# The counts of a bit search added up by a single-pass product of whole numbers in place of a two-pass one

**Trace summary.** One profiled execution on the slowest core, in us unless ns is written; L12 is line 12 of the kernel. 1 busy time (PEld: TensorE's weight loads), 2 busy tenths in 40 slices (PEclk: granted clock), 3 DMA queues, 4 the chain that ended last, 5 costly groups with the idle time before them and its releaser, 6 DMA issues. The chain is left out here.

```text
span 1979.6 us, 26734 instructions
## 1 busy us (share of the span) xinstructions
PE 1586.2 (80%) x9845; PEld 921.8 (47%) x9867; DVE 1378.5 (70%) x1719; ACT 1228.8 (62%) x2290; POOL 536.0 (27%) x368
## 2 busy tenths in 40 slices
PE   5655889898886329799668888888887769999997
PEld 2222444444434214498333333333332348888886
DVE  4885998989864563375588777877772358676765
ACT  5764997989844002254436676776777428788885
POOL 0222887878761007577000000000000000000000
PEclk8886999999996559899869999999999769999999
DMA  3113545465515101253291101111000023111101
GB/s 101 68 68 136 213 170 213 170 213 175 207 62 185 40 20 53 78 170 120 79 288 34 34 18 35 20 33 34 18 19 2 1 98 125 46 54 43 53 12 43
DMA packets 94370, 175.64 MB, mean 89 GB/s; under 512 B 15258, under 2 KB 51354, under 8 KB 92570
## 3 DMA queue, kind: packets, MB, share of 16 engines
q1 hardware_dynamic: 87586, 163.95, 25.8%
q0 software_dynamic: 6656, 10.00, 1.6%
HBM read 130.52 MB, written 42.89 MB: 88 GB/s over the span
## 5 line engine op out<-in xcount | busy, mean ns | idle before, releaser
L1717 ACT ACTIVATE attn_prob<-attn_p_s 128x512 f32<-128x512 f32 (+3 forms) x768 | 334.1, 489 | 174.5 <-PE attn_p_s L1585 102.1
L1781 DVE TENSOR_REDUCE attn_mx<-attn_p_m 128x2 f32<-128x1024 f32 (+2 forms) x320 | 345.3, 1114 | 76.0 <-PE attn_p_m L1613 40.2
L668 POOL TENSOR_TENSOR scan_hc<-scan_h,scan_c_bc 128x1024 f32<-128x1024 f32 x128 | 299.1, 2360 | 89.2 <-DVE scan_h L641 89.1
L641 DVE TENSOR_TENSOR_SCAN scan_h<-scan_decay,scan_p_b 128x1024 f32<-128x1024 f32 x128 | 284.2, 2269 | 2.3 <-POOL scan_hc L668 1.2
L547 PE MATMUL scan_p_y<-scan_hc,main_ident 128*128 128x512 f32 x512 | 251.1, 614 | 40.5 <-POOL scan_hc L668 29.9
L2120 DVE TENSOR_TENSOR experts_gl<-experts_g,experts_gh 128x1024 fp32r<-128x1024 f32 x128 | 156.5, 1223 | 102.7 <-ACT experts_gh L2098 102.7
L587 ACT ACTIVATE scan_dub_t<-scan_du_t,scan_b_t 128x128 f32<-128x128 f32 x640 | 195.2, 388 | 38.6 <-PE scan_p_b L514 38.4
L2094 ACT ACTIVATE experts_g<-experts_p_h,later_b 128x1024 f32<-128x1024 f32 x128 | 143.3, 1120 | 70.6 <-PE experts_p_h L2066 70.6
L1632 PE MATMUL attn_p_s<-attn_qs,attn_ks 51*128 51x512 bf16 (+3 forms) x768 | 130.2, 335 | 62.3 <-ACT attn_prob L1717 60.4
L1806 POOL DMA_DIRECT2D attn_qs<-attn_mt x64 | 35.8, 565 | 531.3 <-DVE attn_mt L1768 531.3
L1649 PE MATMUL attn_p_o<-attn_prob,attn_vp 128*9 128x512 f32 (+3 forms) x1536 | 161.0, 493 | 0.0
(11 more groups left out here) (291 smaller groups left out, 2970.7 us busy)
## 6 DMA issues: line engine op xcount, KB each, us to landing
scan_c_bc<-bc_scratch SPq DMA_DIRECT2D x128, 512.0 KB, 4.0
experts_share<-wt_scratch SPq DMA_DIRECT2D x32, 512.0 KB, 3.7
kx_scratch<-attn_parts SPq DMA_DIRECT2D x24, 256.0 KB, 4.9
qx_scratch<-attn_parts SPq DMA_DIRECT2D x24, 256.0 KB, 5.0
attn_ks<-kx_scratch SPq DMA_DIRECT2D x32, 192.0 KB, 4.0
attn_qs<-qx_scratch SPq DMA_DIRECT2D x64, 96.0 KB, 4.1
slots_scratch<-router_fill SPq DMA_DIRECT2D x4, 1320.0 KB, 9.0
experts_xr<-slots_scratch SPq DMA_DIRECT2D x16, 330.0 KB, 3.1
```

The lines of the kernel that those rows point to most:

```text
L641: dve.tensor_tensor_scan(h[:, n % SLOTS], decay[:, n % DECAYS], p_b[:, slot], 0.0, ALU.mult, ALU.add).then_inc(s_scan, 1)
L668: pool.tensor_tensor(hc[:, n % SLOTS], h[:, n % SLOTS], c_bc[:, n % CRING], ALU.mult).then_inc(s_hc, 1)
L1717: act.activation(prob[:, n % RING, h, 0:CH - q0], p_s[:, e % 3, 0:CH - q0], ACT.Exp, scale=SCALE).then_inc(s_exp, 1)
L1781: dve.tensor_reduce(mx[:, c, :, pairs[0]:pairs[0] + n, qt:qt + 1], p_m[:, x, :, 0:n * wd].rearrange("p g (h w) -> p g h w", h=n), AX.X, AL ...
```

**Starting point.**

| what | value |
| --- | --- |
| time, median of 3 runs | 1983.33 us (1983.24 to 1988.78) |
| profiled execution | 1981.44 us, span 1979.6 us |
| TensorE busy (matmuls) | 1586.2 us, 80% |
| VectorE busy | 1378.5 us, 70% |
| ScalarE busy | 1228.8 us, 62% |
| GpSimd busy | 536.0 us, 27% |
| the 32 products of the search, matmuls | 18.8 us busy, 42.6 us idle before them |

**Task.**

```python
logits = flat @ gate_w                                   # 4096 tokens x 16 experts
scores = softmax(logits, -1) + gate_b
_, topi = top_k(scores, 2)
weights = take_along_axis(logits, topi, axis=-1)
capacity = ceil(N * K / n_experts * 1.25)                # 640
def per_expert(gid, w1, w3, w2):
    match = topi == gid
    assigned = match.any(-1)
    w_tok = sum(where(match, weights, 0.0), -1)
    vals, idx = top_k(where(assigned, w_tok, -inf), capacity)
    valid = assigned[idx]
    return idx, swiglu(flat[idx], w1, w3, w2) * where(valid, vals, 0.0)[:, None]
```

**Change tried.**

`part` gets a second column and the number format `float32r`, as does a copy of `same` (`same_r`). Both are written once by VectorE ahead of the search: `same_r` by a copy of `same`, and both columns of `part` by a copy of two columns of `same`; the counts go to column 0 afterwards. The product in each of the 32 rounds takes these operands and writes two columns of PSUM, of which column 0 is read as before.

```diff
-        part = ph.sb("part", [P, 1])
+        part = ph.sb("part", [P, 2], mybir.dt.float32r)
+        same_r = ph.sb("same_r", [P, P], mybir.dt.float32r)
...
                 with pe.Fori(1, 33) as n:
                     pe.wait_ge(s_mask, n)
-                    pe.matmul(p_n[:, 0:1], same[:], part[:], start=True, stop=True).then_inc(s_cnt, 1)
+                    pe.matmul(p_n[:, 0:2], same_r[:], part[:], start=True, stop=True).then_inc(s_cnt, 1)
...
-                    dve.tensor_scalar(reach[:], wkt[:], cand[:].bitcast(F32), 0.0, ALU.is_ge, ALU.add, accum_out=part[:]).then_inc(s_mask, 1)
+                    dve.tensor_scalar(reach[:], wkt[:], cand[:].bitcast(F32), 0.0, ALU.is_ge, ALU.add, accum_out=part[:, 0:1]).then_inc(s_mask, 1)
...
+                step(dve.tensor_copy(same_r[:], same[:]))
+                step(dve.tensor_copy(part[:], same[:, 0:2]))
                 step(dve.memset(cand[:], 0))
                 count_reaching(0)
```

**Predicted.** The ring of VectorE and TensorE in the router's bit search was taken to bound the kernel there: 6.7 us saved over 32 products less 0.4 us of copies gives 6.3, so 1983.3 - 6.3 = 1977.0 us, range 1973.0 to 1982.0.

**Outcome.** Change in run time: -0.29%.

The changed kernel takes 1978.68 us (median of 22 runs, 1971.97 to 1983.96) against 1983.74 us before (22 runs, 1975.89 to 1992.81). The medians lie 5.1 us apart. The ratio on record is 0.9971 with a 95% interval of 0.9957 to 0.9985, so by it the gain is 0.29%, or 5.8 us, and lies between 3.0 and 8.5 us. Single runs of either kernel scatter over more than that; what follows is read from the stage in which the change acts, and the whole only confirms it.

The account below looks back on a forecast made before the run.

Parts of the forecast that it names:

- a closed ring: Router's bit search: VectorE counts, TensorE adds counts over partitions, VectorE reads the sum and forms the next candidate.
- That the ring is on the path that sets the end: Router's bit search: nothing else can hide it and experts wait for the router, so the kernel loses what a round loses.
- The price of a pass: Product in each search round: removing the second pass saves its offset, 0.19 to 0.23 us, likeliest 6.7 us over 32 products.
- That a second column costs next to nothing: Product in each search round: widening it to two columns was claimed to add next to no time.
- That the first pass stays, 0.36 us: Product in each search round: the latency of the first pass, 0.36 us, was claimed to remain.
- The copies, 0.4 us: Once ahead of the search on VectorE: 128x128 and 128x2 copies, about 0.2 us each, add 0.4 us.
- The sum, 6.3 us, 1977.0 us: Whole kernel: a net gain of 6.3 us from 1983.3 us, giving 1977.0 us.
- That later stages keep their times and only start earlier: Stages after the router's search: each keeps its time and starts 6.3 us earlier.
- The prediction had allowed the clock some tenths of a us: After the search: the granted clock may rise sooner or later, worth some tenths of a us either way.
- The forecast of no gain by a slow load: Search product: one new-format pass takes as long as both old, by slower load or load-to-result latency; 1983.8 us, no separate chance.
- the bound between its two likely outcomes: Whole kernel: 0.3% faster, 1977.4 us; chances 0.50 for faster by more, 0.45 for within 0.3%, 0.05 for slower by more.

**Why the prediction was right, and where it was not.**

The main cause of the gain is that one of the two TensorE passes left a closed ring. In each of 32 rounds VectorE waits for the product of TensorE and no other engine has work; its wait fell from 0.68 to 0.47 us, and the search from 61.9 to 55.0 us. With all of the change in place but the operands in float32, the wait was 0.68 us and the search 61.9 us again. With two float32r products in each round, they were 0.68 and 61.8 us. The layout and the copies buy nothing, and neither does float32r as long as the passes are two; the count of passes does.

- **That the ring is on the path that sets the end.** Right. ScalarE and GpSimd have no work in the window, and the time from the limit to the first scatter is 30.6 us before and after. Eight products in each round made the search 41.0 us longer than before, and with the 0.5 us of copies the kernel should grow by 41.5; by the ratio it grew by 39.5 us (34.7 to 44.2). That a few us of it are taken up later stays possible within this interval.
- **The price of a pass.** It was read from the offset of the second pass within one product, 0.19 to 0.23 us, and put at 6.7 us in all. It measured 0.216 us a round, 6.9 us in all, and 0.214 us a pass where seven more were added in each round. The estimate took the way the records overlap for the way the passes follow each other; the records alone did not show that this is so, and here it held. That a second column costs next to nothing held too: with float32 operands a matmul took 0.362 us at the median with one column and with two.
- **That the first pass stays, 0.36 us.** Right: one load of 0.288 us and one matmul of 0.373 us are left, and the longest load of the old pair (0.339 us) belongs to its second pass, as two float32r products in a row suggest (0.29, then 0.34). The Trainium skill ("TensorE: Matmul & The Clock Gate", Part 2, "Weight-path perf modes") says that the fast way of loading weights is on when the number of weights is 128 and the input is not FP32. The traces show float32r, at 0.288 us, on the slow side with float32, and bfloat16 at 0.104 us at the same clock; no run here shows whether that shorter load is the fast way.
- **The copies, 0.4 us.** They took 0.50 us, so this term was 0.1 us too low. From start to start the 128x128 copy took 0.26 us and the 128x2 copy 0.24, where about 0.2 with its wait had been put down for each.
- **The sum, 6.3 us, 1977.0 us.** In the trace the stage gains 6.9 - 0.5 = 6.4 us. The kernel gained 5.8 us (3.0 to 8.5) and took 1978.68 us. The 0.6 us between the two are far inside the interval; no run shows them to be real.
- **That later stages keep their times and only start earlier.** This step failed for the single execution: the experts' first scatter began 5.7 us earlier, but the attention block took 599.3 us instead of 592.3, at a mean clock of 0.94 instead of 0.95. Over six traces it took 590.7 to 599.3 us, shortest behind the shortest search. The prediction had allowed the clock some tenths of a us; over the six traces that block alone differs by 8.6 us. That profiled execution was the slowest of 22 and had their lowest mean clock (0.908, median 0.912), so over many runs the gain is there; what moves the clock from run to run stays open.
- **The forecast of no gain by a slow load.** It did not come to pass, as the load is no slower in the new format. Its thought that the latency of a load counts fits the runs: with bfloat16 operands, still one pass, the load is 0.184 us shorter, the wait 0.19 us shorter (0.28 us), the search 49.2 us, and the kernel 11.7 us faster than before (7.5 to 15.9). The expectation ahead of that run, that a pass is bound by the way through the array and not by its load, was wrong. Whether the whole 0.19 us is the load's or some of it the matmul's, that run does not tell apart.

The gain by the ratio, 0.29% (0.15 to 0.43%), falls just short of the 0.3% that the prediction named as the bound between its two likely outcomes. It had given 0.50 to more and 0.45 to less; the interval holds both, so on which side the gain lies is not settled.

**What to carry to other kernels.**

In a ring in which two engines hand one small result back and forth, price the latency of the hand-over and not the busy time: a pass of TensorE taken away was worth 0.215 us a round at the low clock with one or two columns, and it reached the end within the measurement. A narrower format saved nearly twice as much: float32r saved the second pass (0.21 us a round), bfloat16 that and 0.19 us more, with a 128x128 load of 0.104 us in place of 0.288. It is open only to numbers that it holds exactly: the counts here go up to 512, and bfloat16 rounds whole numbers above 256. A gain of 6 us in a kernel in which one other stage differs by 8 us between traces can't be read off one execution; compare the stage itself, and enlarge the effect (eight passes in place of one) to see whether it reaches the end.

**What was not expected of the hardware.**

- The length of a matmul of one or two columns did not go by the columns (0.362 us at the median with float32 operands and either number). With two columns it was 0.373 us with float32r operands and 0.186 us with bfloat16 at the granted clock of 0.50, and the difference (0.187 us) is about that of the weight loads (0.184 us), though the trace draws load and matmul as starting together. The Trainium skill ("TensorE: Matmul & The Clock Gate", "Single matmul latency") has (219 + N) / 1.2 ns for a bfloat16 matmul at the low clock, with N the columns of output; for N = 2 that gives an estimate of 184 ns, and the trace has 186.
- With eight passes in each round the matmuls were busy for 60.4 us of the search in place of 12.5, and the granted clock stayed at 0.50, the 1.2 GHz level.
- Passes of one float32 product and separate float32r products follow each other at the same distance, 0.21 to 0.23 us, so the boundary between instructions costs nothing that shows. With eight products in a round, 0.214 us a pass is less than either record of it, the load (0.333 us) or the matmul (0.352 us).
- The accumulator read of VectorE took 0.08 to 0.09 us with a float32, an fp32r and a bfloat16 result.
